# Input products of the recurrence in two banks, rows loaded in two pieces, a feed-forward bias written by PE, and new engine orders

**Profiler page.** The page is one execution under the profiler, slowest core; times in us unless marked ns, Lnnn a source line. Parts: engine busy times, 40 slices in busy tenths (PEclk is TensorE's granted clock), DMA queues, the critical chain, the costliest instruction groups (busy, mean ns, idle before and its releaser), DMA issues.

```text
span 195.7 us, 5297 instructions; the slowest of 8 cores (194.1 to 195.7 us)
## 1 busy us (share of the span) xinstructions
PE 172.9 (88%) x1887; PEld 121.9 (62%) x1887; DVE 146.7 (75%) x646; ACT 142.0 (73%) x512; POOL 17.0 (9%) x44
## 2 busy tenths in 40 slices
PE   7989689878998979999999987799799999979981
PEld 3566466466776757677666765467479767646750
DVE  0389698789997998889879978979370589569732
ACT  3169987169999998998999933499459779339840
POOL 8100011100111011000000132201100000100011
PEclk9999999999999999999999999999999999999998
DMA  6899999999700000000000000000000000000000
GB/s 103 201 252 292 288 201 357 365 342 352 290 10 5 0 2 3 0 3 0 3 3 3 0 3 0 2 3 0 0 2 3 0 3 0 5 0 0 3 0 25
DMA packets 3486, 15.29 MB, mean 78 GB/s; under 512 B 640, under 2 KB 2176, under 8 KB 2560
## 3 DMA queue, kind: packets, MB, share of 16 engines
q1 hardware_dynamic: 3456, 14.90, 25.2%
HBM read 14.83 MB, written 0.07 MB: 76 GB/s over the span
## 4 chain that ended last, share of the span: by engine, by line
PE 46%; ACT 20%; DVE 12%; DMA 9%; issue 7%; SPq 2%; POOL 1%; POOLq 0%; DVEq 0%
ACT probs L1347 14%; PE turned L1036 12%; DMA rows<-in_rows 9%; PE scores L1001 9%; PE mixed L1056 7%; PE chain_ps L1079 6%; ACT probs_t L1359 4%; DVE probs L1444 3%; PE scores L1079 3%; SPq L869 2%; PE scores L1230 2%; PE scores L953 2%; PE turned L1232 2%; DVE probs_t L1456 1%; POOL rstd L927 1%
## 5 line engine op out<-in xcount | busy, mean ns | idle before, releaser
L1347 ACT ACTIVATE probs<-probs,minus_max 128x256 f32<-128x256 f32 (+1 forms) x176 | 85.4, 489 | 17.4 <-DVE minus_max L1444 17.2
L1036 PE MATMUL turned<-ident_in,probs 128*128 128x128 f32 x336 | 48.7, 280 | 2.6 <-ACT probs L1347 1.7
L1036 PEld LDWEIGHTS turned<-ident_in,probs 128*128 128x128 f32 x336 | 36.5, 141 | 12.2 <-issue 4.8
L1347 ACT ACTIVATION_READ_ACCUMULATOR probs<-probs,minus_max 128x1 f32 x176 | 33.5, 191 | 0.0
L1359 ACT ACTIVATE probs_t<-turned 128x512 f32<-128x512 f32 (+1 forms) x50 | 27.9, 573 | 3.2 <-PE turned L1036 3.2
L1444 DVE CUSTOM_DVE_ANT_0 probs<-scores,bias 128x256 f32<-128x256 f32 x64 | 23.4, 419 | 2.9 <-PE scores L1001 2.7
L927 POOL TENSOR_TENSOR rstd<-moments,minus_half 128x1 f32<-128x1 f32 x21 | 11.5, 548 | 157.3 <-DVE moments L1475 157.3
L1456 DVE COPY probs_t<-turned 128x512 f32<-128x512 f32 (+1 forms) x38 | 24.2, 649 | 1.1 <-PE turned L1036 1.1
L937 PE MATMUL turned<-filler 128*128 128x384 bf16 x82 | 20.4, 358 | 1.2 <-POOL filler L901 1.2
L1444 DVE CUSTOM_DVE_ANT_0 probs<-scores,zeros 128x256 f32<-128x256 f32 x48 | 17.7, 417 | 0.9 <-PE scores L1016 0.5
L1444 DVE DVE_READ_ACCUMULATOR2_ANT minus_max<- 128x1 f32 x176 | 14.5, 82 | 0.0
(11 more groups left out here) (236 smaller groups left out, 267.0 us busy)
## 6 DMA issues: line engine op xcount, KB each, us to landing
bias<-in_bias SPq DMA_DIRECT2D x4, 2048.0 KB, 28.8
w_l<-in_w_l SPq DMA_DIRECT2D x2, 1024.0 KB, 16.2
rows<-in_rows SPq DMA_DIRECT2D x1, 1728.0 KB, 17.1
rows<-in_rows SPq DMA_DIRECT2D x1, 448.0 KB, 7.1
w_l<-in_w_l SPq DMA_DIRECT2D x1, 384.0 KB, 16.6
w_l<-in_early SPq DMA_DIRECT2D x1, 320.0 KB, 7.1
w_l<-in_early SPq DMA_DIRECT2D x1, 192.0 KB, 3.8
w<-in_w SPq DMA_DIRECT2D x1, 192.0 KB, 18.1
```

What stands on the lines that cost most here:

```text
L1036: last = pe.transpose(turned[:, half, q * S + c * P:q * S + (c + 1) * P], probs[gi % 2][:, 2 * half + q, c * P:(c + 1) * P], ident[:, :])
L1347: last = act.activation(out, out, ACT.Exp, bias=minus_max_of(a, s, m, slice(pos, pos + 1)), scale=-1.0, accum_out=sums[s][:, head(a, m, po ...
```

**Starting point.**

| | value |
|---|---|
| measured, median | 197.91 us |
| profiled execution, its own time | 197.49 us |
| its span on the slowest core | 195.7 us (cores: 194.1 to 195.7) |
| PE busy | 172.9 us (88%) |
| DVE busy | 146.7 us (75%) |
| ACT busy | 142.0 us (73%) |
| POOL busy | 17.0 us (9%) |
| chain that ended last | PE 46%, ACT 20%, DVE 12%, DMA 9%, issue 7% |
| of it, "DMA rows<-in_rows" | 9% (starts at 5.90 us, 17.10 us long) |
| the load of 27 rows | 1728 KB, 17.1 us from issue to landing |

**Computes.**

```python
def _L1_xattn_ref(tgt, src, ...):          # 16 heads of width 8
    out = _layernorm(self_attention(tgt) + tgt, sa_g, sa_b)
    out = _layernorm(cross_attention(tgt, src) + out, ca_g, ca_b)
    ff = jax.nn.relu(jax.nn.relu(out @ ff_w1 + ff_b1) @ ff_w2 + ff_b2)
    return _layernorm(ff + out, ff_g, ff_b)

def _L2_xattn_ref(...):                    # 8 heads of width 16
    x = _layernorm(builder_state, g1, beta1)
    base_n = _layernorm(base_state, g1, beta1)
    x = residual + _mha(x, base_n, W_qkv, b_qkv, W_o, b_o)
    residual = x
    xn = _layernorm(x, g2, beta2)
    U = (xn @ W_in.T + b_in) @ Bmat
    def step(s, u_t):
        s = jax.nn.silu(s @ A.T) + u_t
        return (s, s)
    _, states = jax.lax.scan(step, zeros, U.transpose(1, 0, 2))
    x = residual + jnp.einsum('tbs,sh->bth', states, Cmat)
    return x + mod[:, None, :]

x = _L0_xattn_ref(x, ctx_1024, ...)        # self- and cross-attention, feed-forward
x = _L1_xattn_ref(x, ctx_1024, ...)
x = _L2_xattn_ref(x, ctx_1024, ...)
x = _L3_xattn_ref(x, ctx_1024, ...)        # self- and cross-attention, feed-forward
```

**Modification.** The 27 rows that are not L0's are loaded as 11 rows of L1, and, behind the weights `w_l2`, 16 rows of L2 and L3; each reader waits for the load of its own layer. The bias of L1's second feed-forward product, which DVE added after the product, is written into the bank by PE as an identity product ahead of it. The products of the step `l2_u`, which were both in bank 4, go to banks 2 (lane 0) and 3 (lane 1). The order strings of PE, ACT and DVE, the choice of the engine that copies turned probabilities (`COPIES1`, `COPIES3`) and the counts of filler products (`FILLERS1`) are new.

```diff
+L1_ROWS = 18
...
-SEEDED = {"out_projection l1s", "out_projection l2a", "out_projection l3s", "out_projection l3c", "ff2 l3c"}
+SEEDED = {"ff2 l1s", "out_projection l1s", "out_projection l2a", "out_projection l3s", "out_projection l3c", "ff2 l3c"}
...
-               "project v l3s": (LANES_BANK, LANES_BANK)}
+               "project v l3s": (LANES_BANK, LANES_BANK), "l2_u": (2, 3)}
...
-        bank = LANES_BANK if name == "l2_u" else self.bank(name, lane)
+        bank = self.bank(name, lane)
...
-COPIES1 = "BBDAAABAABADAAAACADABCDDCCDDDDCAACBA"
+COPIES1 = "BBAADDDAABAADAAAAAABCBCBCDCDDCDCACCBC"
...
 TENSOR_ORDER1 = (
...
-    "1ts01vvtst1vva0t0st1va1vtstva1tstvavts0tvvt0vt1vv10000111100s1t1s0tvvt0t1vv1001101")
+    "1ts0vv1t1st0vva0tst1vva1tst1vatstvavts0tvvt0vt1vv10000111100s1t1s0tvvt0t1vv1001011")
...
+        def rows_of_layer(name):
+            return {"l0": "rows0", "l1": "rows1"}.get(name[:2], "rows")
...
             load("l1", w_sb["l1"][:, :], t["w_l1"])
-            load("rows", rows[:, L0_ROWS:, :], t["rows"][L0_ROWS * P:].partition_broadcast(P))
+            load("rows1", rows[:, L0_ROWS:L1_ROWS, :], t["rows"][L0_ROWS * P:L1_ROWS * P].partition_broadcast(P))
             load("l2", w_sb["l2"][:, :], t["w_l2"])
+            load("rows", rows[:, L1_ROWS:, :], t["rows"][L1_ROWS * P:].partition_broadcast(P))
...
                 if seeded:
 
-                    if st.name != "out_projection l3s":
-                        pe.wait_ge(sig[f"residual_ready{st.lane}"], RESIDUALS[st.name])
-                    product(0, P, ident, tok["R"][:, s, :], stop=False)
+                    if st.name == "ff2 l1s":
+                        need("rows1")
+                        residual = row("l1_ff2b")
+                    else:
+                        if st.name != "out_projection l3s":
+                            pe.wait_ge(sig[f"residual_ready{st.lane}"], RESIDUALS[st.name])
+                        residual = tok["R"][:, s, :]
+                    product(0, P, ident, residual, stop=False)
                     steps_done({st.lane: st.after})
...
                 elif w == "ff2":
                     if a is L1S:
-                        read_early(dve.tensor_tensor(Z, product, row("l1_ff2b"), ALU.add), st)
-                        link(dve.scalar_tensor_tensor(Z, Z, 0.0, X2, op0=ALU.max, op1=ALU.add))
+                        read_early(dve.scalar_tensor_tensor(Z, product, 0.0, X2, op0=ALU.max, op1=ALU.add), st)
```

More of the change, by code:

```diff
@@ L647 @@
 KEPT1 = "ADAAADDADDAADAAADADADDADADADDDDADDDD"
-COPIES1 = "BBDAAABAABADAAAACADABCDDCCDDDDCAACBA"
+COPIES1 = "BBAADDDAABADAAAAAABCBCBCDCDDCDCACCBC"
 KEPT3 = "DDDADDDA"
-COPIES3 = "DCBCBCBC"
+COPIES3 = "DCBCBCBA"
 TENSOR_ORDER1 = (
-    "1001011s01t0s0tv0vts0tv0v0t10st0v0tv1tv1v010011010s01tstv1tvst0v0v0ts0t0v01v1010ts1t0vv01ts10t11vvt1"
-    "1ts01vvtst1vva0t0st1va1vtstva1tstvavts0tvvt0vt1vv10000111100s1t1s0tvvt0t1vv1001101")
+    "0101011s01ts0t0v0vt0st0vv0t10st0vv0t1vt1v010011010s0ts1t1vtvst0v0v0ts0t0v0v11010ts1t0vv01ts10t11vt1v"
+    "1ts0vv1t1st0vva0tst1vva1tst1vatstvavts0tvvt0vt1vv10000111100s1t1s0tvvt0t1vv1001011")
 SCALAR_ORDER1 = (
-    "1001eeeeeee0ee0eeeeekee0eKeke0eee1keeKeee00keKeeee1kK100011eeeeeekKe1eeeeeeeeekKk0ee0eeeekeeK00ek0ee"
-    "K11ee100eeeKk1ekK0eeeeeKee11eekK1eeeeek11eKk0eeeeeeee1eKeeeeeeekek1eeeeeKeeeeeeKekeeeeeekeeekee0eeek"
-    "eeeeeKkK10000011111000eeee111eeeeKk0eeKeeeeeekK1000111")
+    "1001eeeeeeee0ee0eeeee0ekKkKee0eek1eeeeeke00eeeeke1ekK100011eeeeeeekeK1eeeeeeeekKk0ee0eeeekeeK00ek0Ke"
+    "e11ee100eeeKk1ekK0eeeekee11eKee1Kkeeee11eeK0eeee1eeeeeKeeeeeeeeKe1eeeeeekeeeeKekeeeeeekeeeeeK0eeekee"
+    "eeeKkK10000011111000eeee111eeeeK0eeKeeeeeeK1000111")
 VECTOR_ORDER1 = (
-    "0101mm0mmm1mmmKkmmmkKmmmmm00K1mmm0mmmmm000mmm0mmmm0kmK01001101010101mmm0mmmmm0mmmkmmKmm1m10mmmKmmm0m"
-    "m010mmmmmmm0m0101mmmmmmmm101k1mmm0mmmm1m1K10mmmmmmm0mkKmmkmm1mmm0mK10mmmmKmmmm1k1mmmmmkmmmKmmmmmKmmm"
-    "0K1mmmmm0mKmmk0101011100001011mm1mmmmmm10mmmkmmmm0mkK10011101")
+    "0101mm0mmmmm1m1kKmmmmmkKm00mm0mmmmmmmm00K0m0mmKmmmm0Km01001101010101mmmmmmmm00mmmmkmKmmm110mmmKmmm0m"
+    "m010mmmmmmm0m0101mmmmmmmm1011mmm0mmmm1m1kK1k0mmmmmmmm0k1Kmmkmm0mmmmk0K1mmkmmmmmm1K1mmmmkmmmmKmmmmmKm"
+    "mmk10mmmmm0mKmmk0101011100001011mmm1mmmmm1k0mmmkmmm0mmkK1k0101101")
 TENSOR_ORDER3 = (
@@ L664 @@
 SCALAR_ORDER3 = (
-    "00eeeekeeeeeeeeKeeee1K0100eeeeeeeeeeeeKeeeeK00000000")
+    "00eeeekeeeeeeeKeeeee1K0100eeeeeeeeeeeeKeeeekK00000000")
 VECTOR_ORDER3 = (
-    "011mmmmmmmmK1mmm0mkmm1mmkK0k00010mmmmmm1mmkmmmKmkmmmmkK0k00000")
+    "011mmmmm1mmmKmmm0mkmmm1mkK0k00010mmmmmmm1mkmmmKmkmmmmkK000000")
 FILLERS1 = (
-    "0050016000310000000000000003000000001000000000000000242000100300000000000000000000000000000000000000"
+    "0050016000210000000000000030000000001000000000000000242000103000000000000000000000000000000000000000"
     "0000000000000000000000000000000000000000000000000000000000000000000000000000000001000000020026000200"
-    "0000000000010041152")
+    "0000000000010041142")
 FILLERS3 = (
@@ L788, in build @@
         loaded = {k: sem(f"loaded_{k}") for k in ("x", "ident", "l0", "l0_rest", "cols", "consts", "context", "rows0", "masks", "masks3",
-                                                  "rows", "l1", "l2", "l3", "bias10", "bias11", "bias00", "bias01")}
+                                                  "rows1", "rows", "l1", "l2", "l3", "bias10", "bias11", "bias00", "bias01")}
         consts_made = sem("consts_made")
@@ L917, in _ @@
             pool.wait_ge(consts_made, CONSTS_MADE)
-            pool.wait_ge(loaded["rows"], 16)
+            pool.wait_ge(loaded["rows1"], 16)
             pool.tensor_tensor(row("l1_bo2"), row("l1_bo2"), row("l1_b1"), ALU.add).then_inc(side_bias_ready, 1)
@@ L1187, in build @@
         LOADS = {"x": 16, "ident": 16, "l0": 16, "l0_rest": 16, "cols": 16, "consts": 2 * 16, "context": 16, "rows0": 16,
-                 "masks": 16, "masks3": 4 * 16, "rows": 16, "l1": 16, "l2": 2 * 16, "l3": 16, "bias10": 16, "bias11": 16,
+                 "masks": 16, "masks3": 4 * 16, "rows1": 16, "rows": 16, "l1": 16, "l2": 2 * 16, "l3": 16, "bias10": 16, "bias11": 16,
                  "bias00": 16, "bias01": 16}
@@ L1477, in moments_of @@
                 dve.wait_ge(sig[f"variance_ready{s}"], st.norm)
-                done[0] += st.name not in SEEDED or st.a is L2A
+                reads_bank = st.name in SEEDED and st.a not in (L2A, L1S) or st.name == "out_projection l1s"
+                done[0] += not reads_bank
                 last = dve.scalar_tensor_tensor(centred[s][:, :], src, moments[s][:, 0:1], row(gain),
                                                 op0=ALU.subtract, op1=ALU.mult)
-                if st.name in SEEDED and st.a is not L2A:
+                if reads_bank:
                     last.then_inc(sig["product_read"], 1)
@@ L1582, in vector_phase @@
                 if st.norms:
[L1583 to L1587, removed]
+                    need(rows_of_layer(gain))
                 if w == "load_mask":
@@ L1613, in vector_phase @@
                     if a.biased_qkv:
-                        need("rows")
+                        need("rows1" if a.layer == "l1" else "rows")
                         last = dve.tensor_tensor(out, src, row(a.bv).rearrange("p (h d) -> p h d", h=a.heads), ALU.add)
@@ L1694, in vector_phase @@
                         old, bias = added
+                        need(rows_of_layer(bias))
                         if what == "l0_ln2":
```

**After the run.** New time over old: 0.9851, so faster.

The changed kernel takes 195.16 us (median of four, 194.81 to 195.32) against 198.13 us for the kernel before in the same comparison: a ratio of 0.9851, 95% interval 0.9823 to 0.988, or 2.97 us less. The profiled execution's own time is 194.81 us and its span 193.0 us on the slowest core (192.1 to 193.0), where before had 197.49 and 195.7.

The account below looks back on a forecast made before the run. No one engine was taken to bound the kernel; the chain of waits moves between PE, ACT and DVE, so serial stretches count. 197.9 - 1.5 - 0.6 - 0.4 = 195.4 us, 194.0 to 196.8 eight times in ten.

Parts of the forecast that it names:

- the way into the recurrence: Serial stretch up to the recurrence: two banks and lane 0's product ahead of lane 1's `l2_in` save 1.5 us.
- the last read of the shared bank: Before the recurrence: lane 1's product, its input ready at 141.22 us, waited for this read and ran at 142.93.
- The load of the rows: At L1's rows: DVE's 1.0 us wait for 1728 KB goes as 704 KB land earlier; counted as 0.6 us.
- PE and DVE, full behind the wait: Right behind the rows' wait: both engines are nearly full, so 0.6 us of the 1.0 us is counted.
- The bias on PE: Between a product and its norm: two DVE adds of 0.29 us go; 0.4 us of 0.58 counted.
- PE's extra product is off the path: At the bias step: PE's added product was taken to lie off the path, within the term of 0.4 us.
- The new orders: Orders elsewhere in the kernel: only slack can move; taken as zero, with about a microsecond of error either way.
- The feared loss in the dense stretch: Phase 1, 24 to 125 us: new orders and copies delay PE, costing 3 us, ending at 198.6 us; slower 0.04.

Follow-up runs that it names:

- the second: The changed kernel, not altered further, run once more beside the kernel before on another chip: 194.91 us against 197.15, ratio 0.9884.

**Why the prediction was right in its time, and three of its four terms were mis-sized.**

The forecast was 195.4 us, and the kernel took 195.16 us against 198.13 (ratio 0.9851, 0.9823 to 0.988). The main cause is the way into the recurrence: 1.66 us, gained because the two products that lead into it no longer wait for the readers of one shared bank. The other three terms were mis-sized. The forecast gave them 1.0 us together; measured one by one they are about 0.8 us where the slowest core does not wait for its rows, and 1.6 us where it does. That the sum came out so near is luck.

- **The way into the recurrence, forecast at 1.5 us: right, 1.66 us.** From the start of lane 1's input to the recurrence's first product it was 2.96 us before and 1.30 after. With both products put back into bank 4 and lane 0's put back behind lane 1's input product, it was 2.96 us again, and that kernel took 196.59 us where the kernel before took 197.05.

  The forecast laid this on two banks and on the new place of lane 0's product, ahead of lane 1's input product, and the full 1.66 us takes both: with both products in one bank that was not bank 4, at the new place, the stretch was 1.54 us; with two banks and the old place it was 1.79. Two waits had stood in it. Lane 0's product waited for ACT to read lane 1's input product out of bank 4; lane 1's product then waited until DVE was done with lane 0's. Leaving bank 4 ends the first. The second is ended by the second bank, or all but 0.24 us of it by the new place, which lets DVE start early enough. How the 1.66 us divides therefore depends on the order in which the parts are added: at the old place, one bank other than bank 4 would by estimate give about 2.3 us (DVE done at 140.76 us in the run with two banks and the old place, and from there to the recurrence 0.94 us as in the run with bank 4, against a start at 139.36). That pairing was not run.

  One reading of the forecast was not exact: it put lane 1's wait down to "the last read of the shared bank". The DVE instruction waited for was an addition that does not read the bank and carries the signal; the last copy out of it had ended 0.19 us before (142.68 against 142.87 us). The Trainium skill, "PSUM — Partial Sum Buffer", section "PSUM bank collisions raise a hardware error", asks for semaphores by bank and 32-partition quadrant, in the simple version by bank, and not by address. No run here shows the difference, as these products lie in the same columns of their bank; what the trace shows is such a wait, 0.39 us before lane 0's product, put down to ACT's read.

- **The load of the rows, forecast at 0.6 us: the step that failed was to read the wait of one core as the kernel's.** The profile was that of the slowest core, which waited 1.0 us; of the other seven, one waited 0.2 us and six not at all. In that execution the wait cost 0.83 us to the end (184.57 us from the first query step to the last norm, against 183.74 on a core that did not wait). With the two loads alone in the kernel before, the gain was 0.2 us in a later comparison (ratio 0.9984, 0.9964 to 1.0004), which is not told from nothing, and with one load in the changed kernel the slowest core did not wait. A core that starts late also needs its rows late, so the slowest core waits only when its load is late too. The claim that PE and DVE, full behind the wait, would take up part of it held for little: in the kernel before 0.83 of the 1.0 us was left at the end, and in the changed kernel with one load a core that waited 0.4 us began the recurrence 0.4 us later. This term is the likely reason why the first comparison gave 2.97 us and the second 2.24 us. In the first all four executions of the kernel before took 197.77 us or more. In the second nine of 15 took 197.24 or less, and six took 197.44 to 198.11, with one core 0.4 to 1.1 us above all others; with the two loads alone, none of ten took more than 197.27. That a wait for the rows stood in the longer ones is inferred, since only one execution of the kernel before was profiled.

- **The bias on PE, forecast at 0.4 us: the mechanism was right in lane 0 and wrong in lane 1, and it measured 0.16 us.** "PE's extra product is off the path" holds in lane 0, which gained 0.33 us. In lane 1 the bias product starts only when ACT has read the bank, and the product behind it ends 0.16 us later (counted from each core's first query step); DVE, which comes 0.33 us early, then waits 0.44 us. So about half of the 0.33 us that the addition had cost on DVE comes back on PE, on the same path.

- **The new orders, forecast at zero with an error of a microsecond: mis-sized, about 0.6 us.** With the old orders and all else changed the kernel took 195.73 us, against 194.91 on the same chip. On two cores that began at the same 7.92 us, the difference was 0.55 us at 111 us and 0.62 us at the last norm; that is the figure taken, as the 0.82 us of the medians may also hold what the cores' starts differ by (not shown). The feared loss in the dense stretch did not come; which pieces of the order give the 0.55 us stays open, as they were not taken apart.

Without a wait for the rows the terms measured one by one are 1.66 + 0.16 + 0.6 = 2.4 us, and the whole gives 2.14 to 2.24; the 0.2 to 0.3 us between them is overlap of the terms, or error of the measurements. With the rows' 0.83 us it is 2.97 us, the first comparison. The forecast's 2.5 us lies between: it had too much for the bias, nothing for the orders, and for the rows a figure between the two cases.

**What to carry to other kernels.**

Where single steps of two lanes share a bank, look for the product that waits for the other lane's reader: giving the two products banks of their own took 1.17 us out of a serial stretch, and a new place for one of them in the engine's order another 0.49. Look also at which instruction gives the bank free: here it was one behind the last read, 0.19 us later (moving it was not tried). Before a wait of the slowest core is counted, look for it on the other cores, and line the cores up at their first compute step; on such a scale kernels can be told apart to some 0.15 us where medians of executions cannot, as long as only cores are compared that no load held up. An addition moved from DVE to PE is only free if PE can issue it before it waits for the operand of the product behind it.

**What the runs showed of the hardware.**

The cores run the same program with hardly any scatter of their own: from the first query step to the start of the recurrence, seven cores of the kernel before took 135.03 to 135.17 us, and core 7, which had waited for its rows, 135.89. Nearly all the difference between their spans is in when the first loads let them start (6.89 to 8.18 us) and, on core 7, in one late load. The 1728 KB of rows took 14.2 to 17.1 us from issue to landing on the eight cores of one execution; the 704 KB, 41% of it, took 10.9 to 12.3 us, so that the shorter load saved some 4 us of about 15, far less than its share.
